# A rebuilt prologue for a two-layer transformer: halves swapped on TensorE, latents in two halves, the second group of heads prepared later

## The chip, the cores and the metric

The kernel runs on the 8 cores of one Trainium2 chip. Each core has TensorE (PE, matmuls into PSUM), VectorE (DVE), ScalarE (ACT), GpSimd (POOL) and SyncE (SP, which here issues every DMA). The engines run their own instruction streams and meet at semaphores. The metric is the device time in microseconds of the slowest core. Two cores share one of the four sequences of the batch: each does all of layer 0 for its sequence, and layer 1 for its half of the tokens. No core waits for another.

## The reference, cut to what matters

The input is 4 sequences of 512 tokens with 256 features. Layer 0 is latent attention (16 heads, causal), layer 1 a differential attention, each followed by a feed-forward block with ternary weights; each of the four adds its input and normalizes. The change touches layer 0's attention alone:

```python
q = _rmsnorm(hidden_states @ Wqa, q_a_ln_w) @ Wqb          # 192 latents, 16 heads of 128 + 64
ckv = hidden_states @ Wkva                                  # 64 latents and 64 rotary columns
kv = _rmsnorm(compressed_kv, kv_a_ln_w) @ Wkvb
q_pe = q_pe * cos + _rotate_half(q_pe) * sin
k_pe = k_pe * cos + _rotate_half(k_pe) * sin
attn = jnp.einsum('bhqd,bhkd->bhqk', query, key) * scale    # causal, softmax
out = jnp.einsum('bhqk,bhkd->bhqd', attn, v)
return out.transpose(0, 2, 1, 3).reshape(bsz, q_len, NH * D_V) @ Wo
```

## The kernel before

Numbers that need f32 precision go through TensorE as a high and a low part: ScalarE writes the high part (rounded), VectorE or GpSimd subtracts it from the value for the low part, and a product is three matmuls.

**Latents.** x and the latent weights are loaded and split; TensorE makes the 320 latent columns of each of four token tiles into banks 0 to 3 of PSUM; ScalarE sums the squares (`s_lo_sq` counts two for a tile). GpSimd turns the sums into inverse roots `lrs`, VectorE rotates the keys (`ropet`, `kn`) and normalizes (`qn`, `kn`), TensorE transposes all into banks 4, 5 and 3, and ScalarE and VectorE split them into `qT1h`, `qT1l`, `qT2`, `kTh`, `kTl`.

**Weights.** The 16 heads are four groups of four. `fold_q(g)` multiplies the query weights with the key weights on TensorE (8 matmuls, shown as 16), VectorE scales the result and the rotary part from `rawpe` into `wqf` (`wq_folded`, which counts 2 on `a0.wf` for a group), ScalarE makes `wqh` (`wq_high`), VectorE `wql` (`wq_low`, counted by `a0.wl`). `fold_v(g)` does the same for values and output (4 matmuls, shown as 8), scaled by ScalarE into `wvo`.

**Heads.** `project0(s)` makes the queries of head s (five matmuls of 512 columns), ScalarE copies them to `qf` (`project_copy0`, counted by `a0.projread`), three pairs in turn. The last 64 rows of `qf` are rotated by pairs of heads: SP swaps the halves by two DMAs into `swp` (`swap_halves`), and sines, cosines and sum follow: by VectorE for pair 0 (`rope_first0`), by GpSimd for pairs 1 to 7 (three instructions of 64x1024). ScalarE makes `qh0` (`project_high0`), VectorE for pairs 0 and 1 and GpSimd for the rest make `ql0`, counted by `a0.projlo`.

**Slots.** The attention is 32 units of work: unit n is query tile i of pair p of group n // 8, in the order (3,0), (0,0), (3,1), (0,1), (2,0), (1,0), (2,1), (1,1). A loop over slots n (`STEADY_0`, from -12) gives every engine its part in a fixed order: `scores0(n)` on TensorE (it waits for `exp0` of n-2 and for the pair's `ql0`), `maxima0(n)` on VectorE, `exp0(n-1)` on ScalarE, then `transposes0(n-2)`, the copies of the probabilities, and `pv0(n-4)`; every fourth slot an output projection. Between these stand the heads (one in every second slot from -12), the folds of groups 2 and 3 (`prep0`), the high parts of pairs 2 and on (slots 3, 7, 11, ...), the sums of magnitudes of the feed-forward weights (`magnitudes0`, slots 2, 3, 5) and VectorE's ternary steps (slots 8, 10, 12, ...). So six heads, both folds of groups 0 and 1 and pair 0's rotation come ahead of slot 0. GpSimd works through the pairs in order: rotation of pair p+1 stands behind `ql0` of pair p. What stands behind a waiting instruction on its engine waits with it.

## Time and profile before

| what | value |
|---|---|
| runs (device us of the slowest core) | 361.96, 358.42, 358.30; median 358.42 |
| profiled execution | 362.02 us, with a span of 360.2 us on core 0, the slowest |
| spans of the eight cores | 352.8 to 360.2 us |
| busy: TensorE, VectorE, ScalarE, GpSimd | 302.4, 227.4, 195.1, 191.1 us |
| HBM read | 22.04 MB |

The span goes from a core's first to its last instruction; the profiled execution's time is 1.8 us above it. The granted clock is TensorE's, as a share of full speed. Times within the trace are microseconds from the start of the span of core 0, unless another core is named.

### The profile page before, as it was taken

How to read it: one execution, taken by the hardware profiler on the slowest of the kernel's cores; microseconds unless marked ns; L12 is line 12 of the kernel's file. 1: busy time of each engine (PE TensorE's matmuls, PEld its weight loads, DVE VectorE, ACT ScalarE, POOL GpSimd, SP SyncE). 2: the span in 40 equal slices, each digit the busy share in tenths (PEclk: the TensorE clock that was granted, in tenths of full speed). 3: DMA queues.
4: the chain of work that ended last, by engine and by line, in shares of the span. 5: the costliest groups of instructions: out<-in, count | busy, mean ns of one | idle time of the engine just before them, and what ended most of it. 6: DMA issues, size and time to landing. Idle time of an engine off the chain costs nothing.

```text
span 360.2 us, 5853 instructions; the slowest of 8 cores (352.8 to 360.2 us)
## 1 busy us (share of the span) xinstructions
PE 302.4 (84%) x2078; PEld 250.2 (69%) x2078; DVE 227.4 (63%) x384; ACT 195.1 (54%) x474; POOL 191.1 (53%) x194
## 2 busy tenths in 40 slices
PE   0889438899999999999789785688999999886792
PEld 0767335678787787787678774567888888765582
DVE  2267485247797868434376878768869767674272
ACT  3234252983746565544445646365786648863360
POOL 0200780569194675994145518555877647783142
PEclk9967885999999999999899899799999999999695
DMA  6541896610101010003532320201100101000000
GB/s 203 183 153 29 234 288 224 203 34 2 31 0 32 0 32 0 2 2 115 238 110 67 100 77 0 89 29 59 61 0 2 58 2 59 0 2 2 0 2 29
DMA packets 13757, 24.78 MB, mean 69 GB/s; under 512 B 1952, under 2 KB 8992, under 8 KB 13600
## 3 DMA queue, kind: packets, MB, share of 16 engines
q1 hardware_dynamic: 13728, 24.40, 21.1%
q8 instruction: 17, 0.28, 0.4%
q14 instruction: 12, 0.10, 0.1%
HBM read 22.04 MB, written 0.26 MB: 62 GB/s over the span
## 4 chain that ended last, share of the span: by engine, by line
PE 43%; DVE 8%; POOL 4%; ACT 3%; issue 2%; POOLq 0%; DVEq 0%; ACTq 0%
PE ps L906 38%; PE ps L1011 1%; PE ps L1178 1%; PE ps L514 1%; PE ps L1200 1%; DVE ql L1815 1%; POOL fhl L569 1%; DVE yo L1828 1%; DVE bnst L476 1%; POOL rstd L489 1%; DVE fs L1835 1%; DVE w1l L1720 1%; DVE p L1797 0%; POOL wug L716 0%; DVE fm L710 0%
## 5 line engine op out<-in xcount | busy, mean ns | idle before, releaser
L1610 DVE TENSOR_REDUCE negm<-ps 128x2 f32<-128x1024 f32 (+3 forms) x32 | 26.3, 822 | 31.5 <-PE ps L906 31.4
L1317 ACT ACTIVATE E<-ps,negm 128x512 f32<-128x512 f32 (+3 forms) x64 | 33.2, 531 | 7.7 <-DVE negm L1610 7.3
L906 PE MATMUL ps<-kTh,qh 128*128 128x256 f32 (+2 forms) x64 | 25.0, 390 | 13.4 <-DVE ql L1663 12.1
L831 POOL TENSOR_TENSOR ql<-qf,qh 128x1024 fp32r<-128x1024 f32 x6 | 14.3, 2385 | 38.0 <-ACT qh L1336 38.0
L821 POOL TENSOR_TENSOR swp<-swp,sinq 64x1024 f32<-64x1024 f32 x7 | 16.6, 2366 | 22.2 <-DMA swp<-qf 21.8
L906 PEld LDWEIGHTS ps<-kTh,qh 128*128 128x128 f32 x64 | 12.5, 195 | 19.5 <-issue 18.1
L906 PE MATMUL ps<-pT,c 128*64 128x128 f32 x320 | 24.0, 280 | 0.9 <-DVE oT L1631 0.9
L710 POOL TENSOR_TENSOR fm<-fm,fs 128x512 bf16<-128x512 bf16 x10 | 11.6, 1160 | 23.6 <-DVE fm L1837 23.6
L1011 PE MATMUL ps<-ident,E 128*128 128x128 f32 x160 | 23.8, 281 | 0.0
L906 PE MATMUL ps<-v,pT 128*128 128x256 f32 x96 | 23.4, 379 | 0.0
L906 PEld LDWEIGHTS ps<-pT,c 128*64 128x64 f32 x320 | 17.3, 136 | 7.2 <-issue 7.2
L569 POOL TENSOR_TENSOR fhl<-fhf,fhh 128x512 fp32r<-128x512 f32 x10 | 12.7, 1275 | 17.4 <-ACT fhh L634 17.4
L906 PE MATMUL ps<-kTl,qh 128*128 128x256 f32 (+2 forms) x64 | 21.6, 338 | 0.0
L906 PE MATMUL ps<-kTh,ql 128*128 128x256 f32 (+2 forms) x64 | 21.6, 337 | 0.0
L1345 ACT ACTIVATE pT<-ps 128x512 f32<-128x512 f32 (+1 forms) x16 | 8.8, 548 | 22.0 <-PE ps L1011 22.0
L1433 ACT ACTIVATE E<-ps,negm 128x256 f32<-128x256 f32 (+1 forms) x32 | 18.5, 594 | 1.4 <-DVE negm L1782 1.3
L1326 ACT ACTIVATE qf<-ps 128x512 f32<-128x512 f32 x16 | 9.6, 599 | 17.3 <-PE ps L906 17.3
L1011 PEld LDWEIGHTS ps<-ident,E 128*128 128x128 f32 x160 | 18.5, 145 | 0.4 <-issue 0.3
L906 PEld LDWEIGHTS ps<-v,pT 128*128 128x128 f32 x96 | 17.1, 190 | 1.7
L822 POOL TENSOR_TENSOR qf<-qf,cosq 64x1024 f32<-64x1024 f32 x7 | 17.9, 2561 | 0.0
L825 POOL TENSOR_TENSOR qf<-qf,swp 64x1024 f32<-64x1024 f32 x7 | 17.3, 2472 | 0.5
L1782 DVE TENSOR_REDUCE negm<-ps 128x2 f32<-128x512 f32 (+1 forms) x16 | 15.3, 954 | 3.4 <-PE ps L906 3.1
(250 smaller groups left out, 1002.9 us busy)
## 6 DMA issues: line engine op xcount, KB each, us to landing
raw<-in_w1qkv SPq DMA_DIRECT2D x16, 256.0 KB, 2.8
wraw<-in_ffn SPq DMA_DIRECT2D x3, 1024.0 KB, 9.7
wraw<-in_ffn SPq DMA_DIRECT2D x1, 3072.0 KB, 12.1
rawqn<-in_w0qn SPq DMA_DIRECT2D x4, 512.0 KB, 3.5
rawo<-in_w0o SPq DMA_DIRECT2D x4, 512.0 KB, 5.7
swp<-qf SPq DMA_DIRECT2D x16, 128.0 KB, 2.4
wo<-in_w1o SPq DMA_DIRECT2D x4, 512.0 KB, 4.0
rawpe<-in_w0pe SPq DMA_DIRECT2D x4, 256.0 KB, 4.8
```

Source lines behind the costliest of these rows:

```text
L569: op.tensor_tensor(hidden(fhl, t), wide(fhf[:, t % 2]), r(hidden(fhh, t)), ALU.subtract).then_inc(f.hl, 1)
L710: op.tensor_tensor(fm_, fm_, fs_, ALU.mult).then_inc(s_fwp, 1)
L821: nc.gpsimd.tensor_tensor(w_, w_, sinq[64:128, :].unsqueeze(1).broadcast_to([64, 2, S]), ALU.mult).then_inc(s_rope_mul, 1)
L822: nc.gpsimd.tensor_tensor(q_[64:128], q_[64:128], cosq[64:128, :].unsqueeze(1).broadcast_to([64, 2, S]), ALU.mult).then_inc(s_rope_mul, 1)
L825: nc.gpsimd.tensor_tensor(q_[64:128], q_[64:128], w_, ALU.add).then_inc(s_rope_out, 1)
L831: nc.gpsimd.tensor_tensor(ql0[:, at[0], at[1]], q_, r(qh0[:, at[0], at[1]]), ALU.subtract).then_inc(a0.projlo, 1)
L906: return nc.tensor.matmul(o, l, rr, start=start, stop=stop)
L1011: last = nc.tensor.transpose(o[:, bass.ts(k, P)], E0[:, n % 2, j, bass.ts(k, P)], ident[:])
L1317: last = nc.scalar.activation(E0[:, n % 2, j, 0:kw(i)], o[:, 0:kw(i)], ACT.Exp, bias=negm[:, n % 4, j:j + 1], accum_out=lsum[:, n % 8, j:j ...
L1433: last = nc.scalar.activation(E1[slot][:, j], o[:, 0:WIDTH1[slot]], ACT.Exp, bias=negm[:, n % 4, j:j + 1], accum_out=lsum[:, n % 8, j:j + 1])
L1610: nc.vector.tensor_reduce(negm[:, n % 4, :], o[:, :, 0:kw(unit0(n)[1])], axis=AX.X, op=ALU.max, negate=True).then_inc(a0.negmax, 1)
L1782: nc.vector.tensor_reduce(negm[:, n % 4, :], o[:, :, 0:WIDTH1[slot]], axis=AX.X, op=ALU.max, negate=True).then_inc(a1.negmax, 1)
```

## The change

- **Latents in two halves** (tiles 0 and 1, then 2 and 3): inverse roots, key rotation, normalizing and the query transposes go half by half; `fold_v(0)` stands between the halves on TensorE, the key transposes behind both.
- **Constants**: the rotary tables come ahead of the masks' wait, `rawpe` (the rotary part of the weights) is loaded ahead of `rawqn`, and VectorE scales it (`wq_rope`) before the fold is ready. Two casts of masks go from VectorE to ScalarE.
- **First two pairs**: only four heads are projected ahead of slot 0. TensorE swaps their halves with a 64x64 permutation (`swapper`, `swapped0`: one f32 matmul of 512 columns a head, into banks 5 and 6). VectorE rotates both pairs in halves of tiles, (0, 3) first and (1, 2) second; the second halves' cosines, sums and low parts stand in slots 1 to 3, their high parts on ScalarE in slots 1 and 2. GpSimd begins with pair 2.
- **Second group**: `fold_q(1)` moves behind `scores0(0)`, its high and low parts to slot 1, `fold_v(1)` to slot 8. Heads 4 to 15 go to slots 2, 3, 4, 5, 6, 8, 10, ... 20. The folds of groups 2 and 3 move to slots 4 and 10, for the values to 12 and 16. The high parts of pairs 2 to 7 go to slots 7, 10, 12, 16, 20, 24.
- **DMAs**: the 3 MB of feed-forward weights and y are issued ahead of the first swap by DMA (now pair 2), and so are the loads of group 2's query weights.

The diff, cut to its core:

```diff
-FIRST0 = -12
-STEADY_0 = range(FIRST0, UNITS0 - 1)
-ROPE_AT0 = (FIRST0 + 3, FIRST0 + 5, FIRST0 + 7)
-HIGH_AT0 = (-1, 1) + tuple(4 * pair - 5 for pair in range(2, NH0 // 2))
+STEADY_0 = range(0, UNITS0 - 1)
+FIRST_HEADS = 4
+FIRST_HEAD_BANKS0 = (0, 1, 2, 4)
+HEAD_SLOTS0 = (2, 3, 4, 5, 6, 8, 10, 12, 14, 16, 18, 20)
+HIGH_EARLY_AT0 = {10: 3}
+HIGH_AT0 = {7: 2, 12: 4, 16: 5, 20: 6, 24: 7}
+FOLD_Q_AT0 = {4: 2, 10: 3}
+WQ_HIGH_AT0 = {1: 1, 5: 2, 11: 3}
+WQ_LOW_AT0 = {1: 1, 5: 2, 12: 3}
+FOLD_V_AT0 = {8: 1, 12: 2, 16: 3}
...
+            def head_pe_w0(g):
                 if g:
-                    sp.wait_ge(a0.wf, 2 * g)
+                    sp.wait_ge(a0.wf, 2 * g - 1)
...
+            for t, n in ((qln, "qln"), (kvln, "kvln")):
+                sp.dma_start(t[:], ins[n]).then_inc(s_first, 16)
+            head_pe_w0(0)
...
+            head_pe_w0(1)
             head_w0(1)
             head_vo_w0(1)
...
+            for m in range(3):
+                sp.dma_start(wraw[:, :, bass.ts(m, PIECE)], ins["ffn0"][:, :, bass.ts(m, PIECE)]).then_inc(s_ff0raw[m], 16)
+            sp.dma_start(y[:], ins["x"]).then_inc(s_y, 16)
+            head_pe_w0(2)
+            head_w0(2)
+            for t, n in ((sel, "sel"), (subw, "subw"), (outb, "outb"), (bqk, "bqk"), (vb, "vb")):
+                sp.dma_start(t[:], ins[n]).then_inc(s_small1, 16)
+            for k, n in enumerate(("lamq", "lamk")):
+                sp.dma_start(lamraw[:, k], ins[n]).then_inc(s_small1, 16)
+            swap_halves(2)
+            head_pe_w0(3)
+            head_w0(3)
+            swap_halves(3)
+            head_vo_w0(2)
+            swap_halves(4)
+            swap_halves(5)
+            head_vo_w0(3)
+            swap_halves(6)
+            swap_halves(7)
...
+            for hf in range(2):
+                for n, width in ((0, QL), (1, KVL)):
+                    t, step = lrs[:, n, 2 * hf:2 * hf + 2], 2 * (2 * hf + n)
+                    pool.wait_ge(s_lo_sq, 4 * hf + 3 + n)
+                    nc.gpsimd.tensor_scalar(t, lssq[:, n, 2 * hf:2 * hf + 2], 1.0 / width, 1e-6, ALU.mult, ALU.add).then_inc(s_lrs, 1)
+                    pool.wait_ge(s_lrs, step + 1)
+                    nc.gpsimd.tensor_tensor(t, t, mhalf[:, 0:2], ALU.pow).then_inc(s_lrs, 1)
+            pool.wait_ge(s_const, 2 * 16)
+            pool.wait_ge(a0.projlo, 2)
+            for pair in range(2, NH0 // 2):
...
+                pool.wait_ge(a0.projhi, pair - 1)
...
+            for hf in range(2):
+                pe.wait_ge(s_qn, 2 * hf + 1)
+                for k, bank in ((0, 4), (1, 5)):
+                    for i in range(2 * hf, 2 * hf + 2):
+                        last = nc.tensor.transpose(ps[:, bank, bass.ts(i, P)], qn[:, i, bass.ts(k, P)], ident[:])
+                    if hf:
+                        last.then_inc(s_ltr, 1)
+                if hf == 0:
+                    fold_v(0, 6)
+            pe.wait_ge(s_qn, 4)
+            pe.wait_ge(s_knr, 4)
+            pe.wait_ge(s_lo_sq, 2 * TB)
             for i in range(TB):
-                o = [ps[:, k, bass.ts(i, P)] for k in (4, 5, 3)]
-                nc.tensor.transpose(o[0], qn[:, i, 0:128], ident[:])
-                nc.tensor.transpose(o[1], qn[:, i, 128:256], ident[:])
-                last = nc.tensor.transpose(o[2], kn[:, i, :], ident[:])
+                last = nc.tensor.transpose(ps[:, 3, bass.ts(i, P)], kn[:, i, :], ident[:])
             last.then_inc(s_ltr, 1)
-            fold_v(0, 6)
-            pe.wait_ge(a0.wf, 1)
-            fold_q(1, 7)
...
+                if s < FIRST_HEADS:
+                    n = None
+                    pe.wait_ge(s_lth, 1)
                 else:
+                    n = HEAD_SLOTS0[s - FIRST_HEADS]
                     pe.wait_ge(a0.projread, s)
-                if s >= 6 and head_bank0(s) == 5:
-                    pe.wait_ge(a0.pcopy, n - 2)
-                elif n >= 2:
-                    pe.wait_ge(a0.exp, n)
-                pe.wait_ge(a0.wl, g + 1)
-                three(o, wqh[w][:, 0, h], wql[w][:, 0, h], qT1h[:], qT1l[:], True, False)
+                    if head_bank0(s) == 2:
+                        pe.wait_ge(a0.exp, n)
+                    elif head_bank0(s) == 5:
+                        pe.wait_ge(a0.pcopy, n - 2)
+                        if s == FIRST_HEADS:
+                            pe.wait_ge(s_rope_first, 8)
+                    pe.wait_ge(a0.wl, g + 1)
...
+            def swapped0(s):
+                pe.wait_ge(a0.projread, s + 1)
+                if s >= 2:
+                    pe.wait_ge(s_rope_first, 4)
+                mm(ps[64:128, 5 + s % 2, :], swapper[64:128, :], qf[64:128, s // 2, s % 2], True, True).then_inc(s_first_swap, 1)
...
+                pe.wait_ge(a0.projread, heads0_in(2, n - 1) if n % 2 else 2)
+                if n < 4:
+                    pe.wait_ge(s_first_low, pair + 1)
+                else:
+                    pe.wait_ge(a0.projlo, 2 * g + pair + 1)
...
+            project0(0)
+            project0(1)
+            pe.wait_ge(s_swapper, 1)
+            pe.wait_ge(a0.wv, 1)
+            swapped0(0)
+            swapped0(1)
+            project0(2)
+            project0(3)
+            swapped0(2)
+            swapped0(3)
...
+                scores0(n)
+                if n == 0:
+                    pe.wait_ge(a0.wf, 2)
+                    fold_q(1, 7)
+                if n - 2 >= 0:
+                    if n - 1 in FOLD_Q_AT0:
+                        pe.wait_ge(a0.wf, 2 * FOLD_Q_AT0[n - 1] + 2)
+                    if n - 1 in FOLD_V_AT0:
+                        pe.wait_ge(a0.wv, FOLD_V_AT0[n - 1] + 1)
...
+                if n in FOLD_V_AT0:
+                    pe.wait_ge(a0.pcopy, n - 2)
+                    fold_v(FOLD_V_AT0[n], 5)
+                if n in FOLD_Q_AT0:
+                    pe.wait_ge(a0.pcopy, n - 2)
+                    fold_q(FOLD_Q_AT0[n], 5)
...
+            act.wait_ge(s_masks, 3 * 16)
+            nc.scalar.activation(mask1[:], mask1f[:].unsqueeze(1).broadcast_to([P, 2, 2 * P]), ACT.Copy).then_inc(s_msk1, 1)
+            nc.scalar.activation(blockones[:], blockonesf[:], ACT.Copy).then_inc(s_msk1, 1)
...
+            project_copy0(0)
+            project_copy0(1)
+            project_copy0(2)
+            first_high0(0, 0)
+            project_copy0(3)
+            first_high0(1, 0)
             for n in STEADY_0:
-                if 0 <= n - 1 < UNITS0:
+                if n:
                     exp0(n - 1)
-                if n < 0 and head_at0(n) is not None:
-                    project_copy0(head_at0(n))
-                if 0 <= n - 2 < UNITS0:
+                if n in HIGH_EARLY_AT0:
+                    project_high0(HIGH_EARLY_AT0[n])
+                if n - 2 >= 0:
                     probs_copy0(n - 2)
                 if n in HIGH_AT0:
-                    project_high0(HIGH_AT0.index(n))
+                    project_high0(HIGH_AT0[n])
                 if n in MAGNITUDES_AT0:
                     magnitudes0(MAGNITUDES_AT0.index(n))
-                if n >= 0 and head_at0(n) is not None:
+                if n in WQ_HIGH_AT0:
+                    wq_high(WQ_HIGH_AT0[n])
+                if n == 1:
+                    first_high0(0, 1)
+                if n == 2:
+                    first_high0(1, 1)
...
+            dve.wait_ge(s_first, 5 * 16)
+            wq_rope(0)
+            nc.vector.tensor_copy(swapper[64:128, 0:32], ident[64:128, 96:128])
+            nc.vector.tensor_copy(swapper[64:128, 32:64], ident[64:128, 64:96]).then_inc(s_swapper, 1)
...
+            key_rope(0)
+            normalized(0)
+            key_normalized(0)
+            key_rope(1)
+            normalized(1)
             wq_folded(0, 7)
+            key_normalized(1)
             wq_low(0)
...
+            def first_cosines(pair, hf):
+                dve.wait_ge(a0.projread, 2 * pair + 2)
+                if pair:
+                    dve.wait_ge(s_rope_first, (3, 10)[hf])
+                nc.vector.tensor_tensor(with_cosines(hf), tiles0(qf[64:128, pair], hf), rope_table(cosq, hf), ALU.mult).then_inc(s_rope_first, 1)
+            def first_sines(pair, hf):
+                dve.wait_ge(s_first_swap, 2 * pair + 2)
+                nc.vector.tensor_tensor(tiles0(swp[64:128, pair], hf), tiles0(ps[64:128, 5:7, :], hf), rope_table(sinq, hf), ALU.mult).then_inc(s_rope_first, 1)
+            def first_sums(pair, hf, steps):
+                dve.wait_ge(s_rope_first, steps)
+                nc.vector.tensor_tensor(tiles0(qf[64:128, pair], hf), with_cosines(hf), tiles0(swp[64:128, pair], hf), ALU.add).then_inc(s_rope_first, 1)
+            def first_low(pair, hf):
+                dve.wait_ge(s_first_high, 2 * hf + pair + 1)
+                nc.vector.tensor_tensor(tiles0(ql0[:, 0, 2 * pair:2 * pair + 2], hf), tiles0(qf[:, pair], hf), r(tiles0(qh0[:, 0, 2 * pair:2 * pair + 2], hf)),
+                                        ALU.subtract).then_inc(a0.projlo if hf else s_first_low, 1)
...
+            first_cosines(0, 0)
+            first_sines(0, 0)
+            first_sums(0, 0, 2)
+            first_sines(0, 1)
+            first_low(0, 0)
+            first_cosines(1, 0)
+            first_sines(1, 0)
+            first_sums(1, 0, 6)
+            first_sines(1, 1)
             for n in STEADY_0:
                 if quad_due(n, 8) is not None:
                     o_scaled0(quad_due(n, 8))
-                if 0 <= n < UNITS0:
-                    maxima0(n)
+                maxima0(n)
+                if n == 0:
+                    first_low(1, 0)
+                    wq_folded(1, 7)
+                if n == 1:
+                    first_cosines(0, 1)
+                    first_sums(0, 1, 9)
                 if quad_due(n, 6) is not None:
                     inverse0(quad_due(n, 6))
                 if quad_due(n, 10) is not None:
                     y_added0(quad_due(n, 10))
-                if 0 <= n - 2 < UNITS0 and n % 2 == 0:
+                if n - 2 >= 0 and n % 2 == 0:
                     probs_copy0(n - 2)
-                if prep0(n, 0) is not None:
-                    wq_folded(prep0(n, 0), 5)
-                if n == 1:
-                    low_first0(1)
-                if prep0(n, 2) is not None:
-                    if n > 0:
-                        wq_low(prep0(n, 2))
-                if n in ROPE_AT0:
-                    rope_first0(ROPE_AT0.index(n))
+                if n == 2:
+                    first_low(0, 1)
+                    first_cosines(1, 1)
+                    first_sums(1, 1, 11)
+                if n == 3:
+                    first_low(1, 1)
+                if n in FOLD_Q_AT0:
+                    wq_rope(FOLD_Q_AT0[n])
+                    wq_folded(FOLD_Q_AT0[n], 5)
+                if n in WQ_LOW_AT0:
+                    wq_low(WQ_LOW_AT0[n])
```

## Rows read from the trace of the kernel before

**Rows 1.** Shares of the busiest engines, from the page (busy us, share of the span, instructions).
```profile
PE 302.4 (84%) x2078; PEld 250.2 (69%) x2078; DVE 227.4 (63%) x384; ACT 195.1 (54%) x474; POOL 191.1 (53%) x194
```

**Rows 2.** Stretches of core 0: from:to and length, busy us by engine, granted clock, DMA share, GB/s.
```profile
16.30:19.40 3.10, 0.00 (x0) 0.03 (x1) 2.13 (x6) 0.00 (x0) 1.27 (x1) 1.00 0.58 211
...
19.40:41.70 22.30, 17.43 (x74) 13.02 (x75) 14.83 (x22) 9.23 (x14) 3.55 (x2) 0.76 0.42 121
...
41.70:66.10 24.40, 15.91 (x74) 11.78 (x74) 12.58 (x11) 9.66 (x21) 11.53 (x5) 0.73 0.68 220
...
66.10:79.30 13.20, 13.18 (x118) 10.77 (x118) 5.17 (x12) 12.21 (x29) 9.48 (x4) 1.00 0.49 149
...
79.30:89.20 9.90, 9.90 (x76) 8.25 (x74) 6.85 (x7) 4.86 (x13) 9.23 (x4) 1.00 0.01 2
...
89.20:141.00 51.80, 51.08 (x438) 40.68 (x436) 41.12 (x49) 30.73 (x84) 29.65 (x13) 1.00 0.07 16
```

**Rows 3.** Timeline, core 0, before slot 0: start, us, engine, line, operation, tiles [idle before].
```profile
17.68 0.96 DVE L1577 TENSOR_TENSOR qn<-ps,lrs 128x768 f32<-128x768 f32 x1 [0.97 <-POOL lrs L808]
...
20.70 1.06 ACT L1291 ACTIVATE wqh<-wqf 128x1024 fp32r<-128x1024 f32 x1 [5.51 <-DVE wqf L1551]
...
22.84 3.68 PE L906 MATMUL ps<-rawk,rawqn 128*128 128x64 f32 x16
...
26.28 0.77 PE L906 MATMUL ps<-qT1h,wqh 128*128 128x512 f32 x1
...
27.28 0.63 PE L906 MATMUL ps<-qT1h,wql 128*128 128x512 f32 x1
...
27.71 0.63 PE L906 MATMUL ps<-qT,wqh 128*128 128x512 f32 x1
...
30.93 0.60 ACT L1326 ACTIVATE qf<-ps 128x512 f32<-128x512 f32 x1 [1.40 <-PE ps L906]
...
32.05 1.08 PE L906 MATMUL ps<-rawo,rawv 128*64 128x256 f32 x8
...
34.52 1.22 DVE L1653 TENSOR_TENSOR swp<-swp,sinq 64x1024 f32<-64x1024 f32 x1 [1.74 <-DMA swp<-qf]
...
38.15 2.34 POOL L821 TENSOR_TENSOR swp<-swp,sinq 64x1024 f32<-64x1024 f32 x1 [20.57 <-DMA swp<-qf]
...
38.44 3.13 DVE L1663 TENSOR_TENSOR ql<-qf,qh 128x1024 fp32r<-128x1024 f32 x1 [1.44 <-ACT qh L1336]
...
41.72 0.77 PE L906 MATMUL ps<-kTh,qh 128*128 128x512 f32 x1 [4.89 <-DVE ql L1663]
```

**Rows 4.** Timeline, core 0, GpSimd's power of two elements a row.
```profile
173.56 0.73 POOL L489 TENSOR_TENSOR rstd<-rvar,mhalf 128x2 f32<-128x2 f32 x1
```

**Rows 5.** Timeline, core 0, slots 0 to 9.
```profile
44.82 1.22 DVE L1610 TENSOR_REDUCE negm<-ps 128x2 f32<-128x1024 f32 x1 [3.24 <-PE ps L906]
...
46.53 0.68 ACT L1317 ACTIVATE E<-ps,negm 128x512 f32<-128x512 f32 x1
...
61.18 1.90 ACT L1360 ACTIVATE fjunk<-wraw 128x2048 bf16<-128x2048 f32 x1
...
79.82 2.39 POOL L831 TENSOR_TENSOR ql<-qf,qh 128x1024 fp32r<-128x1024 f32 x1 [2.82 <-ACT qh L1336]
...
82.80 1.89 PE L906 MATMUL ps<-rawk,rawqn 128*128 128x64 f32 x16
...
86.80 1.89 PE L906 MATMUL ps<-wvo,oT 128*128 128x256 f32 x8
...
87.06 2.50 DVE L1551 TENSOR_SCALAR wqf<-rawpe,qln 128x256 f32<-128x256 f32 x1
```

**Rows 6.** Stretches of core 1, the columns of rows 2.
```profile
36.95:60.59 23.64, 16.93 (x74) 12.59 (x74) 10.82 (x11) 9.68 (x21) 11.46 (x5) 0.74 0.68 220
```

**Rows 7.** Span and granted clock by core.
```profile
core 0: 360.2 us, clock 0.927
...
core 1: 354.7 us, clock 0.925
```

229 lines of the change are left out of this document (93 added, 136 removed).

## The prediction, made before the change was run

> **What bounds the kernel now.** I read the busy shares first, then the table of stretches, then the timeline of the prologue. TensorE (PE) is busy 84% of the span, VectorE (DVE) 63%, ScalarE (ACT) 54%, GpSimd (POOL) 53% [rows 1]. The shares hide a split at 66 us. From slot 4 on (66.1) TensorE is busy for 74.2 of 74.9 us at full clock [rows 2], so there only its work counts. Before that it is idle for 8.5 of the 24.4 us between slot 0 and slot 4, for 4.9 of the 22.3 us before slot 0 and for all of 16.3 to 19.4, and its granted clock averages 0.76 and 0.73 [rows 2]. The chain there is: latents normalized (17.68), high weights (20.70), the fold of group 1 in half clock (16 matmuls in 3.68 us), heads 0 and 1 from 26.28, copied by 31.5, halves swapped by DMA and the sines from 34.52, then ql from 38.44, which takes 3.13 us with POOL active from 38.15, and scores 0 at 41.72 [rows 3]. So the prologue is a chain of latencies, and moving work out of it pays until slot 4 and costs its full price behind it.
>
> **To slot 0.** The first matmuls end at the same time (nothing ahead of them is touched but the order of DMAs behind x), so fold q of group 0 still ends at 16.3 [rows 2]. A row sum of two tokens needs a power of two elements, 0.73 us [rows 4], by halves; the second half's follows the last squares (about 15.2) and ends near 16.1, DVE's key rotation by then too. Normalizing half (half of 0.96 us [rows 3] and the 64 columns, 0.8) ends at 16.9, the folded weights (0.9) at 17.8. Before, ACT took them up at 20.70: the rotary part, 0.6, is now done earlier. High weights 1.06 [rows 3] to 18.9, latents high 0.6 to 19.4, low weights to 20.1, and two latent lows of 0.65 to 21.4. TensorE meanwhile does half the transposes, fold v, the rest: no wait. Head 0 ends at about 22.3 where its first matmul began at 26.28 before; the fold of group 1 that stood ahead of it (3.68 us [rows 3]) is now behind slot 0.
>
> From there the first pair's chain is on the path: head 1 (five matmuls 0.43 us apart at half clock [rows 3], 2.1 us, or 1.2 at full), copy 0.6 [rows 3], swap, sines 0.65, sum 0.65, high 0.6, low 0.65. The DVE steps are half of 1.22 us each [rows 3]. Heads 2 and 3 and the second swap run beside this on TensorE and end last: two heads 2.4 or 4.3, copy, two swaps. No trace of before shows the swap (64 by 64 weights, 512 columns, f32). The nearest row is the v fold, 64 columns of weights: 8 instructions of 256 columns in 1.08 us, so 0.54 us for a swap [rows 3]; the output projection with 128 columns, 8 in 1.89 us [rows 5], gives 0.95; at half clock twice these, so 0.5 to 1.9 each. I take 0.54 or 1.0 by clock, since the width is that of the v fold. Below nothing isn't possible, an instruction is added. What goes is the DMA: 1.74 us of wait behind the cosines [rows 3] and SP's issues.
> The Trainium skill, "TensorE: Matmul & The Clock Gate", section Why this matters for your kernels, says that a single matmul with few rows of weights takes as long as one with 128. By it the swap's 64 rows bring no discount, and the sum above takes none.
>
> Slot 0 then starts at 28.6 if the clock stays full and at 32.7 if it is half from 20 on. Before, the idle time of 16.3 to 19.4 came ahead of the fall to half. It is now filled but for a third; TensorE has some 1.6 us of gaps between 18.7 and 21.4 instead. I take a fall that lasts four microseconds: 30.3 against 41.7, **11.4 us earlier**. For core 1 [rows 6] the same steps, 1.7 us earlier, give 28.6 against 36.95: 8.4.
>
> **Slots 0 to 4.** TensorE: scores 0 (1.9), fold q of group 1 (1.9 at full clock [rows 5]), scores 1, scores 2, transposes, head 4. DVE, from the start S of slot 0: sines and sum of pair 1 and second sines to S+2.2, maxima 0 (1.22 [rows 5]) to 3.4, low 4.0, folded weights 4.9, maxima 1, first pair's second half (cosines, sum) to 6.6, low weights 7.8. Head 4 belongs to group 1 and waits for that: S+7.9 to 9.1. Behind it DVE has maxima 2 (9.0), probabilities 9.7, low 10.3, second pair's second half 11.6. ACT has the magnitudes (1.90 [rows 5]) inside, ends them at 10.6, then waits until 11.7 for that sum, makes high (12.3), copies head 4 (12.8), and only then exp 2 (two of 0.68 [rows 5] and their sums, 1.45) to 14.2. Transposes 1 on TensorE wait for that copy (2.8 us idle), and scores 4 for exp 2. So slot 4 is at S+14.4 where it was 24.4: **10.0 us**. Gone are the two ql of 3.1 us and the slow weights, since POOL is silent until pair 2. For core 1 it was 23.64 [rows 6]: 9.2.
>
> **Slots 4 to 8.** Before: 13.2 us, all busy [rows 2]. Added: fold q of group 2 (1.89 [rows 5]) and one head more (6, 7 and 8 against 8 and 9; 1.2), together 16.3. Head 8 waits about 0.9 for low weights behind the third magnitudes on ACT. Then a new wait: the high part of pair 2 is made in slot 7, after the copy of that slot's transposes (1.5 us for scores and transposes, 0.5, 1.05), and POOL's ql of 2.39 us follows [rows 5], ready 5.6 us after slot 7 starts. TensorE has 2.9 us of work there, and scores 8 need it: 2.7 idle. In the kernel before, pair 2's high part was in slot 3 and nothing waited for it. Sum 20.9 (0.8 for smaller steps of mine in slots 4 and 6): **7.7 us given back.**
>
> **Slots 8 to 10.** Before 9.9 [rows 2]. Minus fold q of group 3 (1.89), plus fold v of group 1 (1.08): 9.1. But POOL can only start pair 3 when it has ended ql of pair 2, at the start of slot 8: three steps of 2.4, to +7.2. The high part stands in slot 10 behind exp 9. DVE's ternary step of slot 8 now meets POOL. On before's rows such a meeting is seen: 0.35 us of weights took 2.50 beside POOL [rows 5], ending with POOL's instruction. Maxima 9 is therefore at +8.2, exp 9 at +8.9, high +9.9, ql +12.4 or 12.5 us: scores 10 wait 3.4, **2.6 given back**.
>
> **From slot 10.** TensorE-bound, as before: fold q of group 3 (1.9) and the last head (1.2) are still to do, and slot 11's transposes wait 0.6 for the weights of group 3, whose rotary part runs beside POOL. **3.7 given back.** The later pairs (high in 12, 16, 20, 24; needed in 16, 18, 24, 26) have 0.4 to 10 us of slack. The mask casts moved to ACT (0.8) are hidden between its last squares and the weights, the early 3 MB of DMAs by a queue with nothing else to carry; if not, each costs its own length, under 1 us. Everything behind layer 0's attention is untouched.
>
> **Sum.** Core 0: -11.4 -10.0 +7.7 +2.6 +3.7 = -7.4. The profiled execution took 362.02, with a span of 360.2, so 354.6. It is 3.6 above the median of the runs, 358.42, and core 0 stands 5.5 us behind core 1 [rows 7], of which the clock before slot 0 and the late x explain most. Core 1's sum is -8.4 -9.2 +14.0 = -3.6: the median would be 354.8 with its gain and 351.0 with core 0's. I forecast **354.0**, its own range 350.5 to 357.5.
>
> **Rivals.**
> - *The clock never falls* and the swap costs its low bound: slot 0 at 28.6, no fall behind it, some waits shorter by my rounding: 1.7 more at slot 0 and 2 more behind, 350. For it: TensorE has no idle time as long as the 3.1 us of [rows 2] in the prologue. Chance 0.22.
> - *The clock falls in the new waits* (2.8 us in slot 3, 2.7 before slot 8, 3.4 before slot 10). Core 0 had 0.73 over slots 0 to 4 [rows 2] with idle times there. Three falls of the four microseconds taken above lose 2 each, less where TensorE waits anyway, 5 in all: 359, no difference. Against it: the waits are shorter than most of before's. Chance 0.16.
> - *The swap doesn't do what it says*: four swaps of 1.9 us at half clock in the place of DMAs that ran beside other work, slot 0 at 34: 3.5 less gain, 357.5. Chance 0.09.
> - *POOL becomes the bound*, the slower side. Each pair takes it 9.6 us (four steps of 2.4 [rows 5]), started one behind the other from slot 8 on. If DVE's ternary steps hold each of its steps up for about 1 us, pairs 3, 5, 6 and 7 come 3 us late. Slots 10, 18, 24 and 26 then wait 2 to 3 us each, past their slack: 9 us more, 363. It decides from a POOL pair of over 12 us. Against it: before's steps beside DVE stay near 2.4. Chance 0.08.
> The Trainium skill, "SBUF — State Buffer", section Who interferes with whom, states that VectorE and GpSimd share a pair of ports, and that an instruction of one with two SBUF inputs blocks the other's for its whole length. The 3.13 us of ql beside POOL [rows 3] agrees; by that rule this last case has its mechanism.
>
> **Chances.** The forecast has the remaining 0.45. About 1% (3.6 us) is what a measurement of this kernel can tell from no change: faster is under 354.8, slower over 362.0. Of the forecast's case 0.28 lies under 354.8, with the first rival 0.50; same 0.42; slower 0.08. The range 349.0 to 359.5 leaves out the slower case and the far end of the first.
>
> **What would show it.** Right: scores 0 near 30 (core 0) or 28.6 (others), POOL silent until about 50, no DVE step of 3 us in the prologue, scores 4 near 45, idle TensorE ahead of scores 8 and 10 released by POOL's ql, attention of layer 0 ending 4 to 8 us sooner. Wrong: no wait at scores 8 and 10 (then 349), or granted clock 0.5 behind slot 4, or swaps over 1 us at full clock.

## The result, and the profile of the changed kernel

The changed kernel took 360.25 us (median of 13 runs, 359.57 to 364.94), the kernel before 358.65 us on the same chip (median of 13). The ratio is 1.0062, with a 95% interval of 1.0034 to 1.0090: slower by 0.6%, where I had forecast 354.0 and a range up to 359.5. The profiled execution took 359.71 us. All ratios leave out the executions in which the cores of one die ran longer at a lower clock; the medians hold every execution.

The page's shares answer [rows 1]: TensorE's busy time grew by 1.6 us, VectorE's and GpSimd's fell by a little over 6. The second line is a group of the page (busy us and mean ns of one, then the engine's idle time before it, and what ended it); the third is the same group in the page of the kernel before. Its 12.1 us released by VectorE's ql are gone, and 5.6 released by GpSimd's ql are there instead.
```profile
PE 304.0 (85%) x2076; PEld 247.2 (69%) x2086; DVE 221.1 (62%) x404; ACT 196.2 (55%) x478; POOL 184.6 (52%) x196
...
L915 PE MATMUL ps<-kTh,qh 128*128 128x256 f32 (+2 forms) x64 | 24.2, 379 | 6.0 <-POOL ql L840 5.6
...
L906 PE MATMUL ps<-kTh,qh 128*128 128x256 f32 (+2 forms) x64 | 25.0, 390 | 13.4 <-DVE ql L1663 12.1
```
Spans by core, against [rows 7]: core 0 is 2.3 us shorter, core 1 2.5 longer. Before, core 0 was the slowest by 3.4 us; its gain says little.
```profile
core 0: 357.9 us, clock 0.941
core 1: 357.2 us, clock 0.931
```
Stretches of core 0 from slot 0 on (slots 0 to 4, 4 to 8, 8 to 10, 10 to 31), against [rows 2].
```profile
31.30:45.70 14.40, 10.78 (x67) 8.76 (x67) 12.46 (x18) 9.50 (x22) 0.00 (x0) 1.00 0.70 187
45.70:69.60 23.90, 17.98 (x141) 14.53 (x140) 10.20 (x18) 15.02 (x36) 9.51 (x5) 0.93 0.21 61
69.60:83.20 13.60, 10.94 (x67) 7.86 (x67) 5.39 (x5) 5.14 (x13) 9.47 (x5) 0.87 0.23 69
83.20:162.80 79.60, 79.60 (x663) 63.46 (x663) 45.55 (x66) 44.05 (x122) 54.28 (x27) 0.98 0.07 19
```
Slots 0 to 4 did what the change was made for: 24.4 us became 14.4. But TensorE, which was busy from slot 4 to 10 for all but 0.02 of 23.1 us, is now idle there for 5.9 of 23.9 and 2.7 of 13.6. The timeline of core 0 shows where. The [number] is the idle time ahead of the instruction, and what ended it.
```profile
56.45 3.04 DVE L1619 TENSOR_TENSOR wql<-wqf,wqh 128x1024 fp32r<-128x1024 f32 x1 [2.78 <-ACT wqh L1336]
...
59.75 0.57 PE L915 MATMUL ps<-qT1h,wqh 128*128 128x512 f32 x1 [3.01 <-DVE wql L1619]
...
67.08 2.35 POOL L840 TENSOR_TENSOR ql<-qf,qh 128x1024 fp32r<-128x1024 f32 x1 [8.67 <-ACT qh L1388]
...
69.58 0.47 PE L915 MATMUL ps<-kTh,qh 128*128 128x512 f32 x1 [2.91 <-POOL ql L840]
...
80.69 2.34 POOL L840 TENSOR_TENSOR ql<-qf,qh 128x1024 fp32r<-128x1024 f32 x1 [3.97 <-ACT qh L1388]
...
83.17 0.47 PE L915 MATMUL ps<-kTh,qh 128*128 128x512 f32 x1 [2.66 <-POOL ql L840]
```
Look at the pair in the middle: GpSimd stands idle for 8.67 us, then makes ql of pair 2 while TensorE waits 2.91 us for it. What holds GpSimd is ScalarE's high part, queued late in slot 7. The same repeats at slot 10. Behind both waits the granted clock (last number but two) falls to 0.5, that is 1.2 of 2.4 GHz. Core 1 in steps of 3 us shows it; behind the second wait the 3.4 us at half clock lie across two steps, which therefore read 0.78 and 0.65:
```profile
66.00:69.00 3.00, 1.11 (x5) 0.96 (x6) 0.60 (x1) 0.72 (x4) 2.92 (x2) 1.00 0.00 0
69.00:72.00 3.00, 3.00 (x15) 1.95 (x15) 1.82 (x3) 0.49 (x1) 3.00 (x2) 0.50 0.03 5
...
78.00:81.00 3.00, 0.87 (x10) 0.42 (x8) 0.00 (x0) 0.96 (x2) 1.97 (x1) 1.00 0.00 0
81.00:84.00 3.00, 2.48 (x11) 1.80 (x12) 0.28 (x1) 0.00 (x0) 2.92 (x3) 0.78 0.00 0
84.00:87.00 3.00, 3.00 (x20) 3.00 (x19) 3.00 (x6) 0.60 (x1) 2.92 (x2) 0.65 0.00 0
```
And ahead of slot 0, core 0, in answer to [rows 3]:
```profile
12.50 0.35 DVE L1607 TENSOR_SCALAR wqf<-rawpe,qln 128x256 f32<-128x256 f32 x1 [4.33 <-DMA ident<-in_ident]
...
12.88 1.89 PE L915 MATMUL ps<-rawk,rawqn 128*128 128x64 f32 x16
...
13.87 0.69 POOL L822 TENSOR_TENSOR lrs<-lrs,mhalf 128x2 f32<-128x2 f32 x1
...
16.39 0.56 DVE L1651 TENSOR_TENSOR qn<-ps,lrs 128x384 f32<-128x384 f32 x1
...
24.33 2.66 PE L915 MATMUL ps<-qf,swapper 64*64 64x512 f32 x4
...
29.44 1.93 PE L915 MATMUL ps<-qf,swapper 64*64 64x512 f32 x4
...
31.30 0.50 PE L915 MATMUL ps<-kTh,qh 128*128 128x512 f32 x1
```
The power that the second half of the queries needs ended at 13.87 + 0.69 = 14.56, 1.8 us ahead of its use at 16.39: VectorE was late, having waited until 12.50 for the last of its constants and then worked without a pause. A swap is two instructions, and a pair's two swaps take 1.93 us at full clock (2.66 where part of it was at half).

### The profile page after: what moved, and what is told of

It is laid out like the page before. It is cut to its first block, busy times and chain, and to the rows that moved or that the text cites. A ratio compares the mean times of both kernels' runs of the same rounds, so it can differ in the third digit from the quotient of the medians.

```text
span 357.9 us, 5918 instructions; the slowest of 8 cores (355.9 to 357.9 us)
## 1 busy us (share of the span) xinstructions
PE 304.0 (85%) x2076; PEld 247.2 (69%) x2086; DVE 221.1 (62%) x404; ACT 196.2 (55%) x478; POOL 184.6 (52%) x196
## 4 chain that ended last, share of the span: by engine, by line
PE 60%; DVE 14%; POOL 9%; issue 7%; ACT 5%; DMA 2%; SPq 2%; POOLq 0%; DVEq 0%; ACTq 0%
PE ps L915 53%; PE ps L1044 4%; DMA ident<-in_ident 2%; POOL qf L838 1%; POOL swp L834 1%; PE ps L1221 1%; POOL ql L840 1%; POOL qf L835 1%; PE ps L1243 1%; DVE negm L1693 1%; PE ps L515 1%; DVE ql L1923 1%; POOL fhl L570 1%; DVE yo L1936 1%; DMA swp<-qf 1%
## 5 line engine op out<-in xcount | busy, mean ns | idle before, releaser
L834 POOL TENSOR_TENSOR swp<-swp,sinq 64x1024 f32<-64x1024 f32 x6 | 14.3, 2376 | 40.3 <-DMA swp<-qf 40.1
L840 POOL TENSOR_TENSOR ql<-qf,qh 128x1024 fp32r<-128x1024 f32 x6 | 14.8, 2467 | 32.6 <-ACT qh L1388 32.6
L915 PE MATMUL ps<-kTh,qh 128*128 128x256 f32 (+2 forms) x64 | 24.2, 379 | 6.0 <-POOL ql L840 5.6
L1044 PE MATMUL ps<-ident,E 128*128 128x128 f32 x160 | 24.4, 287 | 2.6 <-ACT qf L1381 2.6
L1397 ACT ACTIVATE pT<-ps 128x512 f32<-128x512 f32 (+1 forms) x16 | 8.8, 549 | 31.7 <-PE ps L1044 31.7
L570 POOL TENSOR_TENSOR fhl<-fhf,fhh 128x512 fp32r<-128x512 f32 x10 | 12.8, 1277 | 17.6 <-ACT fhh L635 17.6
L915 PE MATMUL ps<-kTl,qh 128*128 128x256 f32 (+2 forms) x64 | 21.2, 331 | 0.0
L915 PEld LDWEIGHTS ps<-kTh,qh 128*128 128x128 f32 x64 | 12.1, 188 | 12.1 <-issue 10.9
L915 PEld LDWEIGHTS ps<-v,pT 128*128 128x128 f32 x96 | 17.1, 190 | 1.7
L1518 ACT ACTIVATE pT<-ps 128x256 f32<-128x256 f32 (+1 forms) x16 | 8.0, 499 | 16.6 <-PE ps L1221 16.6
L915 PE MATMUL ps<-fxh,wug 128*128 128x256 f16 x96 | 15.0, 308 | 1.6 <-ACT fxh L520 1.6
```

Source lines behind the costliest of these rows:

```text
L570: op.tensor_tensor(hidden(fhl, t), wide(fhf[:, t % 2]), r(hidden(fhh, t)), ALU.subtract).then_inc(f.hl, 1)
L834: nc.gpsimd.tensor_tensor(w_, w_, sinq[64:128, :].unsqueeze(1).broadcast_to([64, 2, S]), ALU.mult).then_inc(s_rope_mul, 1)
L840: nc.gpsimd.tensor_tensor(ql0[:, at[0], at[1]], q_, r(qh0[:, at[0], at[1]]), ALU.subtract).then_inc(a0.projlo, 1)
L915: return nc.tensor.matmul(o, l, rr, start=start, stop=stop)
L1044: last = nc.tensor.transpose(o[:, bass.ts(k, P)], E0[:, n % 2, j, bass.ts(k, P)], ident[:])
L1397: nc.scalar.activation(pT0[:, n % 3, 0, 0:width], ps[:, 3, 0:width], ACT.Copy).then_inc(a0.pcopy, 1)
```

## The experiments

Times are medians; each ratio is against the kernel before on the same chip. The columns behind are the starts of scores 0, 4, 8, 10 and 31 in the timeline, mean of the eight cores of the profiled execution. The runs were made on several chips, and the kernel before took 358.63 us beside e1 to e4, 360.03 beside f1 and g1 to g3, 358.27 beside o1 and h0 to h2, 358.75 beside f3, f4, h3 and h4, and 358.81 beside h3_again and h5. Medians of different groups carry these differences, the ratios don't. Runs with ratios whose intervals overlap aren't told apart by their times.

| run | us | ratio, 95% interval | 0 | 4 | 8 | 10 | 31 |
|---|---|---|---|---|---|---|---|
| before | 358.65 | | 37.9 | 61.6 | 74.8 | 84.7 | 159.3 |
| changed | 360.25 | 1.0062 (1.0034, 1.0090) | 30.8 | 45.6 | 67.7 | 81.4 | 160.9 |
| e1_no_gates | 353.25 | 0.9803 (0.9737, 0.9868) | 31.0 | 46.1 | 65.1 | 75.4 | 154.2 |
| e2_pair2_only | 356.73 | 0.9931 (0.9893, 0.9969) | 31.4 | 46.3 | 65.4 | 78.6 | 158.1 |
| e3_gates_in_before | 367.31 | 1.0207 (1.0137, 1.0277) | 37.2 | 60.9 | 77.1 | 92.1 | 168.1 |
| e4_no_swap | 360.12 | 1.0009 (0.9970, 1.0049) | 29.6 | 44.5 | 68.0 | 81.6 | 161.2 |
| f1_filled_waits | 356.95 | 0.9926 (0.9896, 0.9956) | 31.5 | 46.4 | 68.6 | 81.0 | 159.9 |
| f3_filled_prologue | 360.02 | 1.0029 (1.0003, 1.0054) | 30.6 | 45.5 | 67.9 | 81.5 | 161.1 |
| f4_all_filled | 357.21 | 0.9946 (0.9915, 0.9976) | 30.3 | 44.7 | 67.0 | 79.5 | 158.4 |
| o1_tables_first | 359.98 | 1.0061 (1.0014, 1.0109) | 30.3 | 45.0 | 67.7 | 81.3 | 160.9 |
| g1_magnitudes_earlier | 353.35 | 0.9838 (0.9780, 0.9895) | 31.4 | 46.2 | 65.2 | 75.2 | 154.5 |
| g2_head4_bank6 | 352.80 | 0.9812 (0.9761, 0.9864) | 31.7 | 43.5 | 62.9 | 75.6 | 154.2 |
| g3_all_three | 353.10 | 0.9828 (0.9763, 0.9893) | 30.0 | 41.8 | 62.1 | 74.4 | 152.9 |
| h0_scales_from_psum | 353.46 | 0.9855 (0.9781, 0.9928) | 31.4 | 46.4 | 65.4 | 75.9 | 154.3 |
| h1_all_and_scales | 353.15 | 0.9818 (0.9735, 0.9902) | 30.9 | 42.7 | 63.0 | 74.8 | 153.1 |
| h2_late_high | 353.31 | 0.9830 (0.9746, 0.9914) | 30.9 | 42.7 | 61.2 | 75.9 | 153.9 |
| h3_high3_slot9 | 351.18 | 0.9781 (0.9722, 0.9839) | 31.5 | 43.3 | 62.7 | 73.6 | 152.4 |
| h3_again | 351.17 | 0.9758 (0.9713, 0.9802) | 30.1 | 41.9 | 61.2 | 72.1 | 151.0 |
| h4_h3_filled | 352.66 | 0.9802 (0.9748, 0.9856) | 29.5 | 41.3 | 62.8 | 73.7 | 152.5 |
| h5_h3_old_order | 351.38 | 0.9767 (0.9725, 0.9809) | 31.3 | 43.1 | 62.5 | 73.4 | 152.3 |

**The two gates.** The first edit:
```diff
-HIGH_EARLY_AT0 = {10: 3}
-HIGH_AT0 = {7: 2, 12: 4, 16: 5, 20: 6, 24: 7}
+HIGH_EARLY_AT0 = {}
+HIGH_AT0 = {6: 2, 8: 3, 12: 4, 16: 5, 20: 6, 24: 7}
```


> The changed kernel with the high parts of pairs 2 and 3 copied one and two slots earlier (pair 2 in slot 6 instead of 7, pair 3 in slot 8 instead of early in 10), so that GpSimd's low parts are ready before scores 8 and 10; nothing is left out. Theory A (the gates of ql): the waits of 2.9 us before scores 8 and 2.7 us before scores 10 go, and with them the stretches of 3 us at a granted clock of 0.5 behind them, which cost 1.5 us each: -5.6 - 3 = about -8 us, 352. Theory B (the work itself, folds and heads squeezed into slots 0 to 10 and the swap, makes the kernel longer, and the waits only take slack): at most -1 us, 359 to 360. In between, -5.6 us and the clock still falling (354.5), would say that the wait counts but that its clock falls for another reason.

Measured: 353.25, so 7.0 us less than the changed kernel. From scores 7 to scores 8 it took 3.0 us less, from 9 to 10 2.7, and from 8 to 9 and from 10 to 11, where the half clock was, 0.5 and 1.6 less; slot 11 gave 0.8 back. TensorE's waits on core 1 between 18 and 110 us no longer name ql (who waits for whom: total, times, longest):
```profile
PE ps L1044 <- ACT qf L1381: 2.6, 1, 2.6
PE ps L915 <- ACT pT L1397: 1.6, 1, 1.6
PE ps L1044 <- DVE wqf L1613: 1.5, 1, 1.5
PE ps L915 <- issue: 1.2, 1, 1.2
```
The second run changes `HIGH_AT0` for pair 2 alone (`{6: 2, 12: 4, ...}`) and keeps `{10: 3}`.

> As the run before, but only pair 2 is moved (slot 7 to 6); pair 3 keeps its place early in slot 10. Nothing is left out. Theory A: -2.9 us of wait and -1.5 us of half clock, 356; the wait before scores 10 stays at 2.7 us. A rival, that the two waits are one backlog of GpSimd and that what is gained at scores 8 is waited for again at scores 10: 0 to -1 us, with the wait at scores 10 grown to over 5 us.

Measured: 356.73, half of the gain; the other wait stayed at 2.7 on every core. The two waits are separate. Then the converse, in the kernel before:
```diff
-HIGH_AT0 = (-1, 1) + tuple(4 * pair - 5 for pair in range(2, NH0 // 2))
+HIGH_AT0 = (-1, 1, 7, 10, 12, 16, 20, 24)   # pair 3 ahead of slot 10's copy of the probabilities
```


> The kernel before, with the high parts of its pairs 2 and 3 copied as late as the changed kernel has them (pair 2 in slot 7, pair 3 early in slot 10; the later pairs one slot later). Nothing is left out. Theory A: the same two waits and their half clock appear, +5 to +8 us, 364 to 366. Theory B: the kernel before has slack that takes them, under +2 us.

Measured: 367.31, so +8.7. Core 1:
```profile
76.85 0.77 PE L906 MATMUL ps<-kTh,qh 128*128 128x512 f32 x1 [2.91 <-POOL ql L831]
...
93.00 0.68 PE L906 MATMUL ps<-kTh,qh 128*128 128x512 f32 x1 [3.47 <-POOL ql L831]
```
with 0.50 behind the first:
```profile
74.00:77.00 3.00, 0.15 (x1) 0.18 (x2) 0.69 (x1) 1.68 (x6) 2.57 (x2) 0.84 0.00 0
77.00:80.00 3.00, 3.00 (x10) 2.09 (x11) 0.00 (x0) 0.00 (x0) 3.00 (x2) 0.50 0.40 90
```
Taken away the two waits give 7.0, added 8.7: the high parts' place alone costs more than the 4.4 us (358.42 to 354.0) that the whole change was forecast to bring. In this run the later pairs' high parts also stand one slot later; it shows no cost, since slots 11 to 31 took 68.0 us against 68.8. On cores 2 and 6 no half clock followed the first wait, though it was 2.90 us long there too.

**The clock's share.** Ahead of the wait for ql:
```diff
+                if n in (8, 10):
+                    for _ in range(11):
+                        mm(ps[:, 0, :], wqh[0][:, 0, 0], qT1h[:], True, True)
```


> The changed kernel with eleven matmuls of 512 columns, whose result nobody reads, put between the wait for the exponential and the wait for ql ahead of scores 8 and of scores 10: about 2.6 us of work in each of the two waits of 2.9 and 2.7 us. Nothing is left out. Theory A (the granted clock falls because TensorE stands still in the wait): the stretches at 0.5 behind the two waits go, the waits themselves stay, so 1.7 us each, -3.4 us, about 357. Rival (the clock falls in this part of the kernel whatever TensorE does in the wait): no gain, 360, and +1 us or so where the filler runs past the end of the wait.

Measured: 356.95. TensorE does useless work in the waits, and in the same steps as above (core 1) the clock stays:
```profile
69.00:72.00 3.00, 2.88 (x16) 1.91 (x15) 0.10 (x1) 0.00 (x0) 2.92 (x2) 1.00 0.00 0
72.00:75.00 3.00, 3.00 (x22) 1.81 (x22) 3.00 (x3) 0.56 (x2) 2.92 (x3) 1.00 0.08 12
...
81.00:84.00 3.00, 2.73 (x12) 1.72 (x10) 0.00 (x0) 0.00 (x0) 2.92 (x2) 1.00 0.00 0
84.00:87.00 3.00, 3.00 (x28) 2.98 (x28) 2.66 (x5) 0.60 (x1) 3.00 (x2) 1.00 0.00 0
```
From scores 8 to 9 it took 5.6 instead of 7.1, and from 10 to 11 6.4 instead of 7.9: 1.6 for each of the two stretches. From slot 8 to 31 only 1.8 us of it were left, since slot 11 takes 0.9 more and slot 9 0.4 more, where the filler runs over; the rest, 2.3, came behind slot 31. There the changed kernel had 3.4 us at half clock, from 173 to 176 us on, on all eight cores and this one on none. That stretch has its own price: over the 160 cores of all twenty profiles, the 79 that had it needed 195.7 us behind scores 31, the 81 others 194.1. Why it comes or not, no run shows. By medians f1 is 3.3 us below the changed kernel, by the two ratios 4.9; the 1.6 for each stretch rests on the timelines and not on these.

The same helper in three more places (f3: three matmuls ahead of the first transposes and three behind those of kn; f4: these, 11 in slot 3 and 12 before head 8 as well):

> The changed kernel with filler matmuls (results never read) in the two longest waits of TensorE before head 0: three of 512 columns ahead of the first transposes of qn, three of 128 columns behind the transposes of kn. Nothing is left out. Five of eight cores of the changed kernel ran 3.6 to 4.0 us at half clock between 20 and 40 us, and three none. Theory A (those falls follow the waits of 0.9 and 0.7 us): they go, slot 0 is at 29.9 on every core, and as the slowest core is one with the fall, -1 to -1.5 us, 359. Rival: they come from elsewhere (the fillers raise no clock): 0, and +0.3 us for the fillers.

> The changed kernel with fillers in all five of its long waits: before head 0 (as the run before), in slot 3 before the transposes (11 of 512 columns), before head 8 in slot 6 (12), before scores 8 and 10 (11 each). Nothing is left out and every wait stays as long. If the clock is the whole difference to my forecast's rival of a clock that never falls (350), then all half clock before 110 us goes: five stretches less 1.7 us each on the slowest core, of which the run with two of them filled showed 3.3: -6.5 to -7 us, 353 to 354. Rival, that a fall left out in one place comes in the next: 356 to 357 as with two waits filled.

Measured: 360.02 and 357.21. The fillers did keep the clock (f4 had none at half between 14 and 110 us on any core, the changed kernel 10.2 to 17.1 us of it), and scores 31 came 2.5 us earlier. But the fillers before head 8 overran (slot 6 took 7.8 us; without a fall it takes 6.2). With only the prologue filled (f3) the fall before slot 0 went on all cores but one, and the time did not change: on three cores instead of one a fall now came in slot 6. f4 contradicts the 353 to 354 that I expected if the clock alone was missing.

**The swap and the first wait.** Without the swap matmuls, the sines reading `qf`:

> The changed kernel without the four matmuls that swap the halves of heads 0 to 3: the products with the sines read the unswapped halves, so this run leaves the swap out and its output differs by it. My price of the swap: four matmuls of 0.4 to 0.9 us, 1.5 to 2.6 us in all on the path to slot 0, so -1.5 to -2.6 us, 357.7 to 358.8. Theory B, where the swap is what makes the change lose (they cost more than their rows say, by their waits and by VectorE's): -4 us or more. Under -0.5 us would say that slot 0 waits for something else, VectorE's rotation or the key.

Measured: 360.12. Slot 0 began 1.2 us earlier on the mean, a little under the 1.5 to 2.6 that I had priced (a swap takes 0.93 at full clock, and there are four, partly beside other work), and at slot 8 nothing of it was left. On seven of eight cores the half clock now followed the wait before head 8 (slot 6 took 8.9 us on the mean instead of 6.6), where before it followed the one in slot 3. On its own the swap isn't what makes the change lose.

The tables' loads ahead of `head_w0(0)`:

> The changed kernel with the loads of the key's cosines and sines and of the identity issued ahead of the no-rope weights of group 0; nothing else, and nothing left out. VectorE's first wait ended at 12.5 us by the identity's load, issued at 6.0. Theory A (that load is why slot 0 began 2.5 us later than I had forecast): the wait ends 0.9 to 1 us earlier (two issues of 0.47 us are passed), the folded products may come up to 0.9 us later, and slot 0 begins 0.5 to 1 us earlier: 359.3 to 359.8. Rival: the fold of group 0, whose weights now land later, becomes the gate: 0 or +1 us.

Measured: 359.98; slot 0 came 0.4 us earlier. On core 1 VectorE's first instruction now follows a wait of 0.45 us:
```profile
9.65 0.35 DVE L1607 TENSOR_SCALAR wqf<-rawpe,qln 128x256 f32<-128x256 f32 x1 [0.45 <-DMA ident<-in_ident]
```
2.85 us earlier than on core 1 of the changed kernel, over six times what slot 0 gained. So ident's load was the last wait of that chain, and not all that set the time. On the mean of the cores the second half is now normalized 0.3 us behind its power instead of 2.3, but ScalarE's high weights start only 0.3 us earlier, and the fold of group 0, whose weights land later in this order, starts 0.8 later.

**Where the next microseconds are.** On top of e1: magnitudes in slots 2, 3, 4; head 4 in bank 6 with its copy in slot 3; both with the tables first (g3).

> The version with pairs 2 and 3 copied early (353.25 us), and with ScalarE's third magnitude pass (1.9 us) in slot 4, where ScalarE waits 2.4 us for a matmul, instead of slot 5, where it stands ahead of the high part of the folded weights of group 2. Nothing is left out. Theory A: the high part is 1.9 us earlier and VectorE's low part too, so the wait of 3.0 us before head 8 in slot 6 shrinks to about 1 us, and the half clock behind it (3.4 us long, 1.7 us of cost) goes: -2 to -3.7 us, 349.5 to 351.3. Rival: VectorE's low part then runs beside all three of GpSimd's products of pair 2 and takes 3 us as before, or the wait just moves to slot 7: 0 to -1 us, 352.3 to 353.3.

> The version with pairs 2 and 3 copied early (353.25 us), and with head 4 put in PSUM bank 6 instead of 5, and ScalarE's first high part of pair 1 and the copy of head 4 moved from slot 2 to slot 3, behind exponential 2. Nothing is left out. Theory A: the wait of 2.6 us in slot 3 (transposes behind the copy of head 4, which stands behind a high part that waits for VectorE's sums) goes, with its half clock where it has one: -2.6 to -4.3 us, 349 to 350.7. Rival: the stop only moves, to scores 4, since exponential 2 and VectorE are as late: 0 to -1 us, 352.3 to 353.3.

> Both of the two edits above together on the version of 353.25 us, and the loads of the key's cosines, sines and the identity issued ahead of the no-rope weights of group 0 instead of behind them, so that VectorE's first wait ends about 1 us earlier. Nothing is left out. Theory A: -2.6 (slot 3), -2 (head 8), -1.7 to -3.4 (one or two stretches at half clock that no longer follow) and -0.5 to -1 (slot 0): -6 to -8 us, 345 to 347. Rival: the clock falls somewhere else instead, or the two waits are one chain, and only one of them is gained: -2 to -3 us, 350 to 351.

Measured: 353.35, 352.80 and 353.10. None can be told from e1. For g1 and g2 that is the rival; g3 missed even its rival's 350 to 351. The wait in slot 3 does go in g2 (slot 4 at 43.5 against 46.1), but nothing of it is left at slot 10 (75.6 against 75.4). VectorE's timeline in g3, core 1, says what takes it, with GpSimd's instructions between:
```profile
57.54 2.36 POOL L840 TENSOR_TENSOR ql<-qf,qh 128x1024 fp32r<-128x1024 f32 x1 [1.17 <-ACT qh L1388]
...
58.62 1.31 DVE L1686 TENSOR_SCALAR ffscale<-ffscale 128x3 f32<-128x3 f32 x1
...
59.98 2.38 POOL L834 TENSOR_TENSOR swp<-swp,sinq 64x1024 f32<-64x1024 f32 x1
60.02 2.36 DVE L1688 TENSOR_TENSOR ffscale<-ffscale 128x1 f32<-128x1 f32 x1
...
62.31 2.37 POOL L835 TENSOR_TENSOR qf<-qf,cosq 64x1024 f32<-64x1024 f32 x1
62.41 2.29 DVE L1689 TENSOR_SCALAR ffabs<-ffscale 128x3 f32<-128x3 f32 x1
...
64.73 0.69 DVE L1694 TENSOR_REDUCE negm<-ps 128x2 f32<-128x512 f32 x1
64.75 2.35 POOL L838 TENSOR_TENSOR qf<-qf,swp 64x1024 f32<-64x1024 f32 x1
```
Operations on one and three columns of SBUF take 1.31, 2.36 and 2.29 us, each up to the end of a GpSimd instruction (59.9, 62.4 and 64.7), while a reduction of PSUM runs beside the next one in 0.69. The changed kernel, whose gates kept GpSimd idle just then, ran them in 0.15 to 0.17. The Trainium skill, "SBUF — State Buffer", section Who interferes with whom, has the same rule: where both want the shared pair of ports, whoever issues first keeps it for the whole instruction. A VectorE instruction with at most one SBUF input doesn't contend outside the two-port modes, but a tensor_scalar between tiles of SBUF can enter one. The rows agree with the blocking; which mode the two slow TENSOR_SCALAR ran in, they don't show. So:
```diff
-scale_step(nc.vector.tensor_scalar(ffscale[:, 0:3], ps[:, 5, 0:3], 1.0 / (DE * D), 1e-8, ALU.mult, ALU.add))
-nc.vector.tensor_scalar(ffscale[:, 3:6], ffscale[:, 0:3], 0.5, None, ALU.mult)
+nc.vector.tensor_scalar(ffscale[:, 3:6], ps[:, 5, 0:3], 0.5 / (DE * D), 0.5e-8, ALU.mult, ALU.add)
+nc.vector.tensor_scalar(ffabs[:, 4:7], ps[:, 5, 0:3], -0.5 / (DE * D), -0.5e-8, ALU.mult, ALU.add)
+scale_step(nc.vector.tensor_scalar(ffscale[:, 0:3], ps[:, 5, 0:3], 1.0 / (DE * D), 1e-8, ALU.mult, ALU.add))
...
+                if n == 28:
+                    ffn_products0()
```


> The version with pairs 2 and 3 copied early (353.25 us), with VectorE's small operations for the ternary scales (columns of 1 and 3 elements) reading PSUM where they can and the two others moved to slot 28. Nothing is left out. In that version's profile GpSimd is idle or nearly so when they run, so theory A (they cost only beside a GpSimd instruction) expects no more than -1 us, 352.3 to 353.3; rival (they cost something by themselves): -2 us.

> The version of 353.1 us with three edits (head 4 in bank 6, magnitudes earlier, tables first), and the scales as in the run before. In its profile three of VectorE's operations of 1 and 3 elements took 1.31, 2.36 and 2.29 us, each up to the end of one GpSimd instruction, maxima 7 and exponential 7 came 6 us late, and TensorE waited 2.2 us before head 9, with 3.4 us of half clock behind it on most cores. Theory A: wait and half clock go, -2.2 - 1.7 = -3.9 us, 349.2. Rival (GpSimd's chain for pair 3, whose high part ScalarE awaits in slot 8, is the real stop): -1 us or less, 352.

> As the run before, and in slot 6 ScalarE copies head 8 before it waits for GpSimd's rotated pair 2 instead of behind it. The sums of magnitudes on TensorE wait 1.2 us for that copy. Theory A: -1.2 us against the run before, 348. Rival: exponential 6 and the low part of pair 2 come as late as before, and the wait moves to scores 8: no difference.

Measured: 353.46, 353.15 and 353.31. h0 has no gain, as its theory A has it (the operations cost only beside GpSimd); h1 and h2 have none either, as their rivals have it. The operations shrank to 0.15 us (h1, core 1)
```profile
57.52 0.16 DVE L1685 TENSOR_SCALAR ffscale<-ps 128x3 f32<-128x3 f32 x1 [2.89 <-PE ps L915]
57.60 0.15 DVE L1686 TENSOR_SCALAR ffabs<-ps 128x3 f32<-128x3 f32 x1
57.67 0.15 DVE L1687 TENSOR_SCALAR ffscale<-ps 128x3 f32<-128x3 f32 x1
...
66.33 1.06 ACT L1388 ACTIVATE qh<-qf 128x1024 fp32r<-128x1024 f32 x1 [3.30 <-POOL qf L838]
...
67.97 0.55 PE L915 MATMUL ps<-kTh,qh 128*128 128x256 f32 x1 [2.29 <-issue]
```
and TensorE's wait, 2.2 us before head 9 in g3, became 2.29 before scores 9: ScalarE waited 3.30 us ahead of the high part of pair 3, for which GpSimd needs three steps behind ql of pair 2. So that high part has to stand elsewhere: `HIGH_EARLY_AT0 = {9: 3}` in the place of slot 8, on top of h1.

> The version of 353.15 us (three edits and the scales from PSUM) with ScalarE's high part of pair 3 early in slot 9, behind exponential 8, instead of in slot 8, where ScalarE waits in it for GpSimd's rotation and TensorE 2.3 us for ScalarE. Theory A: the wait before scores 9 goes, and GpSimd's low part of pair 3 ends as scores 10 are due or up to 1 us after: -1.3 to -2.3 us and the half clock of 3.4 us behind it where there is one: 350 to 351. Rival: GpSimd's chain is the bound, and the wait of 2.3 us moves to scores 10: 0.

Measured: 351.18, and once more, with more runs, 351.17:

> The version of 351.18 us once more, with more runs, for its interval: 350.5 to 351.8.

A wait of 1.47 us is left, in slot 10 (core 1), released by GpSimd:
```profile
72.65 0.47 PE L915 MATMUL ps<-kTh,qh 128*128 128x512 f32 x1 [1.47 <-POOL ql L840]
```
At 0.9758 (0.9713 to 0.9802) this version is faster than both kernels. Against e1 (0.9737 to 0.9868) the intervals overlap; the mean start of scores 31 is 1.8 and 3.2 us earlier in its two profiles. Filling its prologue, or loading in the old order, adds nothing that these runs can tell:

> As the run before, with the fillers before head 0. Theory A (the slowest core is one whose clock falls before slot 0; cores without any fall ended at 344.7 to 345.2 in the version of 353.15, the slowest at 351.1): -2 to -4 us against the run before, 347 to 349. Rival: no difference to it.

> The version of 351.18 us with the loads of the tables in the changed kernel's order again (behind the no-rope weights of group 0). Nothing is left out. If the long stretches at half clock before slot 0 come from the late weights, they go back to 3.6 us and the slowest core gains: 349.5 to 350.5, though slot 0 is up to 0.5 us later on a core without a fall. Rival: the order makes no difference to the clock: 351 to 352.

Measured: 352.66 and 351.38. With the fillers the falls before slot 0 (10.2 and 13.7 us at half on two cores of h3, 3.4 on most others) were gone, and four cores had 3.4 or 6.8 us at half in slots 6 to 8.

## Why the prediction was wrong

The failed steps are taken on core 1, whose sum was -3.6 and whose span grew by 2.5: 6.1 us too little. They are 2.5 to slot 0, 0.3 in slots 0 to 4, 1.2 in slots 4 to 8, 1.1 in slots 8 to 10 and 1.0 behind. The largest single term is one that the sum had at nothing, since I left it to a rival: what the clock costs behind the new waits, 1.6 us each behind scores 8 and 10, and as much once more behind the wait in slot 3 or in slot 6. Small savings of other steps hide a part of it.

- **To slot 0**: forecast 28.6, measured 31.1. The number is core 0's 30.3 less 1.7, so one fall of the clock was in it; core 1 had one, 3.4 us from 21.2 on. What failed stands ahead of head 0: "DVE's key rotation by then too". Less 1.7, my steps have the power end at 14.4, the second half normalized at 15.2 and the high weights made at 17.2. On core 1:
```profile
14.04 0.69 POOL L822 TENSOR_TENSOR lrs<-lrs,mhalf 128x2 f32<-128x2 f32 x1
...
16.40 0.56 DVE L1651 TENSOR_TENSOR qn<-ps,lrs 128x384 f32<-128x384 f32 x1
...
17.97 1.06 ACT L1336 ACTIVATE wqh<-wqf 128x1024 fp32r<-128x1024 f32 x1 [0.72 <-DVE wqf L1613]
```
  The power was there at 14.7, VectorE used it 1.7 us later, and the high weights were ready at 19.0, 1.8 late. o1 shows that the wait for ident alone doesn't explain it (0.4). The swap was mis-sized too: I took the 0.54 of the v fold because of its width, and it is 0.93, next to the 0.95 that I had as upper bound from the output projection. The width isn't what made the v fold cheap: in the trace its eight instructions start two by two, 0.01 us apart in a pair and 0.21 to 0.26 from pair to pair, while the two of a swap start 0.43 to 0.48 apart. On core 5, without a fall after 20, the way from head 0's copy (22.5) to slot 0 (29.8) took 7.3 us where I had 6.3 at full clock; four swaps at 0.39 more each are 1.6, enough for it.
- **Slots 0 to 4**: forecast -9.2 on core 1 and 14.4 us on core 0; measured -8.9 and 14.4. Right, the wait for the copy of head 4 included (2.8 forecast, 2.59 measured).
- **Slots 4 to 8**: forecast 7.7 given back, measured 8.9 on core 1. (The steps listed add up to 20.7 and 7.5, not to 20.9 and 7.7.) The wait at scores 8 was right (2.7; 2.91). The wait before head 8 was mis-sized, 0.9 against 1.6 (core 1) to 3.0 (core 0); the low weights took 3.04 us beside GpSimd on core 0 and 1.5 to 1.6 on cores 1, 2, 4 and 5. And there were 3.4 us at half clock in either slot 3 to 4 or slot 6 to 7, which the sum has at nothing.
- **Slots 8 to 10**: forecast 2.6, measured 3.7. The wait was forecast at 3.4 and is 2.65; the half clock behind the first one, at nothing in the sum, costs 1.6 (f1).
- **From slot 10**: forecast 3.7, measured 5.0 up to slot 31 and 4.7 up to the end. The half clock costs 1.6 there, again at nothing in the sum. I had also miscounted: before, the v folds of groups 2 and 3 stood in slots 2 and 10, so one more (1.08) is left behind slot 10. Of these 6.4 us 5.0 showed.
- **The choice between cases**: I gave the clock's falls in the new waits 0.16, at 359, "against it: the waits are shorter than most of before's". That sentence failed. Every core showed them behind scores 8 and 10, and granted clock 0.5 behind slot 4 was one of my own signs of being wrong. This rival's 5 us stands against the 3.1 that the two stretches cost there, and the one in slots 3 to 7, 3.4 us at half speed, so 1.7. Its 359 came nearest to the 360.25.
- *POOL becomes the bound* fell: its four steps for a pair took 9.5 us together, not 12, and it was idle 8.67 us before ql of pair 2. *The swap is dear* fell as a cause (e4).

So the mechanism that I named, work moved out of slack and given back by the late ql, was right, as e1, e2 and e3 show from both sides. Its size was not: the sum took a loss of 14.0 us behind slot 4 where core 1 lost 17.3, and a gain of 17.6 ahead of it where core 1 had 14.8. Most of the first is what the clock costs behind the waits, most of the second VectorE's late start. Open stays why the falls move instead of going (e4, f3, h4), why two cores of e3 had none behind the same wait, and why f1 had no stretch at half clock behind slot 31.

## What to carry to other kernels

A wait of TensorE costs its length and, where the clock falls behind it, about half as long again: here 2.8 us became 4.4. Price both, and look for the instruction that the awaited engine could have had earlier; moving ScalarE's high part of one pair by a slot was worth 3.5 us, and the whole rebuilt prologue only pays with such moves. Once the two largest waits were gone here, single repairs showed nothing: the time went into the next wait of an in-order engine (ScalarE, waiting in its queue for GpSimd), and only with that one moved too did the time go down further (351.17 and 351.18 against 353.25), by 2 us that aren't clear of the noise.

## What the runs showed of the hardware

- In the changed kernel the granted clock fell to 0.5 (1.2 GHz) for 3.4 us behind waits of 2.6 to 3.0 us, on all eight cores at scores 8 and 10, and useless matmuls in the waits kept it at 1.00 (2.4 GHz) there. A stretch costs 1.6 us. It isn't certain behind each such wait: two cores of e3 had none behind 2.90 us, and core 0 of the changed kernel none behind the 2.59 us of slot 3. Removing one elsewhere (e4, f3, h4) often let another appear a few slots on.
- A matmul of f32 operands with 64 rows and 512 columns is two instructions and takes 0.93 us (two swaps from 29.44 to 31.30), where the fp32r ones of 512 columns follow each other at 0.23 us. The v fold's instructions, 64 columns of weights each, started two by two.
- VectorE operations on 1 or 3 columns of SBUF took up to 2.36 us beside GpSimd, 0.15 to 0.17 us while it was idle, and 0.15 us from PSUM.
